# A decoder layer on one core: the first batch's q and k as products of their own, the identity as a transfer by itself, and new orders on four engines

**Profile.** The page is one execution under the profiler, slowest core; times in us unless marked ns, Lnnn a source line. Parts: engine busy times, 40 slices in busy tenths (PEclk is TensorE's granted clock), DMA queues, the critical chain, the costliest instruction groups (busy, mean ns, idle before and its releaser), DMA issues.

```text
span 133.7 us, 3197 instructions
## 1 busy us (share of the span) xinstructions
PE 123.2 (92%) x1083; PEld 95.9 (72%) x1083; DVE 106.3 (79%) x349; ACT 72.7 (54%) x230; POOL 31.0 (23%) x59
## 2 busy tenths in 40 slices
PE   6979879999987799999999999999999997899991
PEld 5635658897764687866877986687889675688891
DVE  0634898988699997797999696999689749799672
ACT  4369974999999335898620778311154632611300
POOL 8205500533361040422030222003022023020120
DMA  4999994000000000000000002000002000002002
GB/s 127 322 291 289 341 331 116 7 2 5 0 0 0 5 0 5 0 0 2 2 5 0 5 0 78 0 0 7 2 0 78 5 0 0 0 6 72 2 5 78
DMA packets 8032, 7.33 MB, mean 55 GB/s; under 512 B 2360, under 2 KB 7888, under 8 KB 7888
## 3 DMA queue, kind: packets, MB, share of 16 engines
q1 hardware_dynamic: 7296, 6.66, 16.1%
q10 hardware_dynamic: 720, 0.47, 1.1%
HBM read 6.07 MB, written 1.05 MB: 53 GB/s over the span
## 4 chain that ended last, share of the span: by engine, by line
PE 69%; DVE 12%; DMA 6%; issue 4%; ACT 4%; SPq 4%; DVEq 0%; ACTq 0%
PE ebank L1187 29%; PE chain L1187 6%; DMA rms_col<-in_L_attn_rms_w 6%; PE chain L1325 6%; PE chain L1352 4%; PE chain L1310 4%; DVE probs L913 3%; PE front L1187 3%; PE front L1403 2%; PE front L1179 2%; PE chain L1330 2%; PE chain L1179 2%; PE chain L1379 2%; DVE zb L962 1%; PE chain L1368 1%
## 5 line engine op out<-in xcount | busy, mean ns | idle before, releaser
L913 DVE TENSOR_TENSOR probs<-chain,dec 128x512 f32<-128x512 f32 x32 | 20.0, 682 | 1.5 <-PE chain L1310 1.3
L1044 DVE SCALAR_TENSOR_TENSOR acc<-ebank,gate_y,acc 128x256 f32<-128x256 f32 x38 | 16.4, 476 | 2.2 <-PE ebank L1187 2.1
L1187 PE MATMUL ebank<-w_e_hi,h3T_hi 128*128 128x512 f32 (+1 forms) x52 | 17.3, 413 | 0.7 <-DVE acc L1044 0.7
L1187 PE MATMUL ebank<-w_e_lo,h3T_hi 128*128 128x512 f32 (+1 forms) x52 | 15.9, 386 | 0.0
L1187 PE MATMUL ebank<-w_e_hi,h3T_lo 128*128 128x512 f32 (+1 forms) x52 | 15.9, 386 | 0.0
L1310 PE MATMUL chain<-qx,kT 32*128 32x256 f32 x128 | 9.2, 399 | 2.6 <-DVE probs L913 1.5
L417 POOL TENSOR_TENSOR acc<-acc,biases 128x512 f32<-128x512 f32 x4 | 5.2, 1294 | 26.1 <-DVE acc L1044 26.1
L1187 PEld LDWEIGHTS ebank<-w_e_hi,h3T_lo 128*128 128x128 f32 x52 | 9.6, 188 | 2.2
L1187 PEld LDWEIGHTS ebank<-w_e_lo,h3T_hi 128*128 128x128 f32 x52 | 9.6, 187 | 2.2
L378 POOL TENSOR_TENSOR rot_b<-qk,cst 128x128 f32<-128x128 f32 x16 | 6.9, 452 | 17.0 <-ACT qk L514 17.0
L1187 PEld LDWEIGHTS ebank<-w_e_hi,h3T_hi 128*128 128x128 f32 x52 | 8.3, 189 | 3.2 <-DVE acc L1044 1.9
(11 more groups left out here) (197 smaller groups left out, 315.0 us busy)
## 6 DMA issues: line engine op xcount, KB each, us to landing
w_e<-in_L_ffn_We SPq DMA_DIRECT2D x2, 1024.0 KB, 10.3
dec<-in_decay SPq DMA_DIRECT2D x1, 1024.0 KB, 8.2
out<-outb SPq DMA_DIRECT2D x8, 128.0 KB, 1.7
xin<-in_x SPq DMA_DIRECT2D x3, 256.0 KB, 5.7
w_qkv<-in_L_attn_Wq SPq DMA_DIRECT2D x1, 256.0 KB, 4.0
w_qkv<-in_L_attn_Wk SPq DMA_DIRECT2D x1, 256.0 KB, 5.0
w_qkv<-in_L_attn_Wv SPq DMA_DIRECT2D x1, 256.0 KB, 5.2
w_o<-in_L_attn_Wo SPq DMA_DIRECT2D x1, 256.0 KB, 6.7
```

The costliest lines, as they stand in the source:

```text
L913: nc.vector.tensor_tensor(probs[:, t, r], chain[:, r], dec[:, r], ALU.mult).then_inc(s_sc, 1)
L1044: nc.vector.scalar_tensor_tensor(out=outb[:, t, :] if last else acc[:, t, :], in0=bank, scalar=gate_y[b % 2][:, t, e:e + 1], in1=acc[:, t, ...
L1187: mm = pe.matmul(dst, a[ka][:, c, a_cols], b[kb][:, c, b_cols], start=(n == 0 and c == 0), stop=(n == 2 and c == KC - 1))
```

**Old kernel.**

- time, median of 3 runs: 135.25 us (135.09 to 136.15)
- time of the profiled execution: 135.52 us
- its span in the profile: 133.7 us
- TensorE busy: 123.2 us (92%)
- VectorE busy: 106.3 us (79%)
- ScalarE busy: 72.7 us (54%)
- GpSimd busy: 31.0 us (23%)
- TensorE busy from 0 to 10 us / 10 to 20 us: 7.79 / 8.41 us
- TensorE busy from 40 to 60 us: 17.84 us
- TensorE busy from 60 to 80 us / 80 to 100 us: 19.95 / 19.84 us
- transfers: share of the engines' time from 0 to 10 us / 10 to 20 us: 0.82 / 1.02
- granted TensorE clock in each of these stretches: 1.00

**Reference program.**

```python
def _L0_attn_ref(x, Wq, Wk, Wv, Wo, rms_w):
    q = (x @ Wq).reshape(B, T, H, D)     # B 4, T 256, H 16, D 16
    k = (x @ Wk).reshape(B, T, H, D)
    v = (x @ Wv).reshape(B, T, H, D)
    q, k = _rotary(q), _rotary(k)
    q, k, v = (t.transpose(0, 2, 1, 3) for t in (q, k, v))
    attn = _lightning_attn(q, k, v, slopes)   # chunks of 128 rows: decayed scores, and a state between chunks
    attn = _rms_norm(attn.transpose(0, 2, 1, 3).reshape(B, T, E), rms_w)
    return attn @ Wo

def _L0_xattn_ref(p, k_v, W_k, b_k, ln_gamma, ln_beta):
    kv = k_v @ W_k.T + b_k
    out = jnp.einsum('bij,bjd->bid', p, kv)
    sim = jnp.einsum('bid,bjd->bij', out, kv) * 256 ** (-0.5)
    sim = (sim - mean(sim)) * rsqrt(var(sim) + EPS) * ln_gamma + ln_beta
    return jax.nn.softmax(sim, axis=-1)

def _L0_ffn_ref(x, Wr, We, be):
    logits = jnp.einsum('bsd,de->bse', x, Wr)
    w, sel = jax.lax.top_k(logits, 2)
    gate = ...                            # softmax of the two, spread over 8 experts
    for e in range(8):
        out = out + gate[..., e:e + 1] * (x @ We[e] + be[e])

x = x + _L0_attn_ref(_layernorm(x), ...)
x = x + _L0_xattn_ref(_layernorm(x), ctx_512, ...)
x = x + _L0_ffn_ref(_layernorm(x), ...)
```

**Modification.**

- The identity matrix, the first 128 columns of `consts`, is loaded by a transfer of its own with a semaphore of its own; the transposes of batch 0 wait for that one. ScalarE waits for the rest of `consts` only in batch 0's `queries_keys`.
- Batch 0's product of q and k with 512 columns becomes two of 256 columns. The first tile's two stand ahead of the transposes of the context.
- One of the five products that keep TensorE occupied at the start moves behind the transposes of the context.
- The lists of TensorE, VectorE, ScalarE and GpSimd are put in a new order. The set of stages is the same.
- VectorE's first product of an expert in a batch waits for its own earlier additions also where it had not (batches 1 to 3).

```diff
 # ScalarE
             act.dma_start(xin[0][:, 1], x[0, P:T]).then_inc(s_x0[1], 16)
-            act.dma_start(cst[:], consts).then_inc(s_cst, 16)
+            act.dma_start(ident, consts[:, 0:C_COS]).then_inc(s_id, 16)
+            act.dma_start(cst[:, C_COS:], consts[:, C_COS:]).then_inc(s_cst, 16)
...
-            act.wait_ge(s_cst, 16)
             act.wait_ge(s_const, 6)
...
                 act.wait_ge(s_rs1, b + 1)
+                if b == 0:
+                    act.wait_ge(s_cst, 16)
...
+            x_transposed(0,0)
             high_weights(0)
-            x_transposed(0,0)
+            x_transposed(0,1)
             high_weights(1)
+            queries_keys(0,0)
             context_transposed(0)
             context_weights()
             high_weights(2)
-            x_transposed(0,1)
-            queries_keys(0,0)
+            values(0,0)
             context_sums(0)
+            center_x(1,0)
             context_centered(0)
-            center_x(1,0)
             queries_keys(0,1)
             head_queries(0,0)
             context_keys(0)
-            values(0,0)
             values(0,1)
...
 # VectorE
-                    if e:
+                    if e or b:
                         dve.wait_ge(s_exd, TILES * E * b + n - 1)
...
             x_stats(0)
             low_weights(0)
             x_stats(1)
+            low_weights(1)
             rotate(0,0)
-            low_weights(1)
             scale_wo()
             rotate(0,1)
+            low_weights(2)
             x_low(1,0)
-            low_weights(2)
             decay_scores(0,0,0)
             decay_scores(0,0,1)
+            mask_states(0)
             x_low(1,1)
-            mask_states(0)
             decay_queries(0)
             decay_scores(0,1,0)
             x_stats(2)
             decay_scores(0,1,1)
+            rotate(1,0)
             x_stats(3)
             x_low(2,0)
-            rotate(1,0)
-            rotate(1,1)
             add_squares(0,0)
...
             residual1(0)
+            rotate(1,1)
+            low_small()
+            x_low(2,1)
+            low_experts(0)
             mask_states(1)
             decay_queries(1)
-            low_small()
-            low_experts(0)
+            rotate(2,0)
             sim_variance(0)
-            rotate(2,0)
...
             add_experts(2,0)
             sim_variance(3)
+            softmax_input(3)
             add_experts(2,1)
-            softmax_input(3)
             residual2(3,0)
             residual2(3,1)
             x2_low(3,0)
+            x2_low(3,1)
             add_experts(2,2)
-            x2_low(3,1)
+            route(3)
             add_experts(2,3)
-            route(3)
...
 # TensorE
                 if b == 0:
-                    pe.wait_ge(s_cst, 16)
+                    pe.wait_ge(s_id, 16)
                     pe.wait_ge(s_xc0, t + 1)
...
+            def first_queries(t):
+                pe.wait_ge(s_h1, t + 1)
+                pe.wait_ge(s_wqkv[0], 16)
+                full_product(qk_bank(0, t)[:, 0:D], h1T_full, w_qkv, slice(t * P, (t + 1) * P), slice(0, D))
+
+            def first_keys(t):
+                pe.wait_ge(s_wqkv[1], 16)
+                full_product(qk_bank(0, t)[:, D:2 * D], h1T_full, w_qkv, slice(t * P, (t + 1) * P),
+                             slice(D, 2 * D)).then_inc(s_qk_ps, 1)
...
-            keep_clock(chain[:, 2])
             transpose_x(0,0)
             transpose_x(0,1)
+            first_queries(0)
+            first_keys(0)
+            context_weights()
             transpose_context(0)
-            context_weights()
-            project_qk(0,0)
+            keep_clock(chain[:, 2])
+            project_v(0,0)
             context_product(0)
-            project_qk(0,1)
+            first_queries(1)
+            first_keys(1)
             transpose_qk(0,0)
-            project_v(0,0)
             transpose_keys(0)
             project_v(0,1)
             transpose_x(1,0)
             scores(0,0)
             transpose_qk(0,1)
+            transpose_x(1,1)
             states(0)
             project_v(1,0)
-            transpose_x(1,1)
             scores(0,1)
             project_v(1,1)
             project_qk(1,0)
             project_qk(1,1)
             transpose_x(2,0)
-            transpose_x(2,1)
             attend(0)
...
             bias_product(2)
             expert(2,2,0)
+            transpose_x2(3,0)
+            transpose_x2(3,1)
             expert(2,2,1)
-            transpose_x2(3,0)
             expert(2,3,0)
-            transpose_x2(3,1)
+            logits(3)
             expert(2,3,1)
-            logits(3)
```

More of the change, by code:

```diff
@@ L264, in decoder_layer @@
         s_x = [sem(f"x{b}_loaded") for b in range(B)]
+        s_id = sem("identity_loaded")
         s_x0 = [sem(f"x0_tile{t}_loaded") for t in range(TILES)]
@@ L424, in _ @@
             rotary_cross(1,0)
+            x_rstd(2)
             rotary_cross(1,1)
-            x_rstd(2)
             rms_rstd(0)
@@ L432, in _ @@
             sim_rstd(0)
+            keys_for_states(2)
             rotary_cross(2,1)
-            keys_for_states(2)
+            rotary_cross(3,0)
             x2_rstd(0)
-            rotary_cross(3,0)
             rms_rstd(1)
+            keys_for_states(3)
             rotary_cross(3,1)
-            keys_for_states(3)
             x1_variance(1)
@@ L674, in _ @@
             context_keys(0)
-            values(0,0)
             values(0,1)
+            center_x(1,1)
             x_transposed(1,0)
-            center_x(1,1)
-            negate_beta()
[L680 to L686, removed]
+            x_transposed(1,1)
+            head_queries(0,1)
+            high_experts(0,0)
+            values(1,0)
+            values(1,1)
+            high_experts(1,0)
+            queries_keys(1,0)
+            center_x(2,0)
+            high_small()
+            negate_beta()
+            queries_keys(1,1)
+            high_experts(0,1)
             center_x(2,1)
-            queries_keys(1,0)
-            queries_keys(1,1)
             x_transposed(2,0)
-            x_transposed(2,1)
[L692 to L698, removed]
-            values(2,0)
-            center_x(3,1)
-            head_queries(1,1)
[L702 to L707, removed]
+            center_x(3,0)
+            attention_squares(0,0)
+            attention_out(0,0)
+            attention_squares(0,1)
+            attention_out(0,1)
+            center_x(3,1)
+            head_queries(1,0)
+            x_transposed(2,1)
+            values(2,0)
+            x1_transposed(0,0)
+            center_x1(0,0)
+            x1_transposed(0,1)
+            center_x1(0,1)
+            queries_keys(2,0)
+            keys_product(0)
+            context_transposed(1)
+            head_queries(1,1)
             values(2,1)
-            queries_keys(2,0)
             square_similarities(0,0)
@@ L718, in _ @@
             head_queries(2,0)
+            head_queries(2,1)
             x_transposed(3,1)
-            high_experts(0,1)
             softmax_exp(0,1)
-            head_queries(2,1)
+            queries_keys(3,0)
+            x2_transposed(0,0)
             square_x2(0,0)
-            x2_transposed(0,0)
             x2_transposed(0,1)
             square_x2(0,1)
-            queries_keys(3,0)
+            queries_keys(3,1)
             gate_exponent(0)
             attention_squares(1,0)
+            attention_squares(1,1)
             attention_out(1,0)
             attention_out(1,1)
-            attention_squares(1,1)
             gates_transposed(0)
-            queries_keys(3,1)
             high_experts(1,1)
+            expert_biases(0)
             x1_transposed(1,0)
-            expert_biases(0)
             x1_transposed(1,1)
@@ L746, in _ @@
             context_centered(2)
+            context_keys(2)
             values(3,0)
-            context_keys(2)
             softmax_exp(1,0)
+            values(3,1)
             softmax_exp(1,1)
             head_queries(3,0)
-            values(3,1)
             head_queries(3,1)
+            attention_squares(2,0)
             attention_out(2,0)
-            attention_squares(2,0)
             attention_squares(2,1)
+            attention_out(2,1)
             x2_transposed(1,0)
-            attention_out(2,1)
+            x2_transposed(1,1)
             square_x2(1,0)
-            x2_transposed(1,1)
             square_x2(1,1)
@@ L774, in _ @@
             gates_transposed(1)
+            expert_biases(1)
             softmax_exp(2,0)
-            expert_biases(1)
+            softmax_exp(2,1)
             attention_squares(3,0)
             attention_squares(3,1)
-            x2_transposed(2,0)
             attention_out(3,0)
             attention_out(3,1)
-            softmax_exp(2,1)
             square_x2(2,0)
+            x2_transposed(2,0)
+            square_x2(2,1)
             x2_transposed(2,1)
-            square_x2(2,1)
             x1_transposed(3,0)
             x1_transposed(3,1)
+            center_x1(3,0)
```

(87 more changed lines are left out.)

**After the run.** Run time went up by 1.3%.

The changed kernel takes 137.44 us (median of 10 runs, 137.16 to 137.79) against 135.44 us for the kernel before in the same set of runs; the ratio is 1.0132 (95% interval 1.0098 to 1.0167). It is slower by 1.3%, and the time lies outside the range of 132.8 to 136.0 us. The profiled executions were 138.19 us (span 136.4) and 135.52 us (span 133.7), so the two traces show 2.7 us of difference, some 0.7 us more than the medians.

What follows compares the result with a forecast made beforehand. TensorE, busy for 123.2 of 133.7 us, was taken as the bound, so only its gaps could be won. Start 0.2, middle 0.8 and end -0.2 gave 0.8 us off 135.25, about 134.4 us, range 132.8 to 136.0.

Steps and rivals of the forecast that it cites:

- at the end I count a loss of 0.2 us: End: softmax's input of batch 3 ahead of an expert's additions lengthens the 0.7 us wait for them; net loss 0.2 us.
- The claim that the new list can remove the wait for x2: End: putting batch 3's softmax input ahead of an expert's additions can remove TensorE's 0.4 us wait for x2.
- in the middle the new lists can win part of the gaps between 40 and 60 us; I take 0.8 us: Middle, 40 to 60 us: new lists win 0.8 us of TensorE's 2.2 us of gaps.
- the gain of the start should mostly be swallowed: 0 to 0.3 us: Start: q and k come earlier, but the chain runs through rms_col's transfer, so only 0 to 0.3 us is gained.
- The strongest way to the other side: Later rotation of batch 1's tile 1 and later additions leave TensorE waiting, some 1 us more; 136.3 us, no chance given.
- Its first condition: Batch 1: the later rotation of tile 1 leaves TensorE waiting where it had work; no size of its own.

Runs made afterwards that it cites:

- The first half of the new end alone: Kernel before with the new lists only from batch 2's attend up to batch 3's similarities, without the added wait; 136.4 to 137.84 us, ratio 1.01.

**Why the prediction was wrong.**

The change made the kernel 1.3% slower (137.44 us against 135.44), where 134.4 us, 0.6% faster, was forecast. The change was cut into three pieces, each run without the others: the new start (the identity's transfer, the two products of q and k, the lists up to the first decayed scores), the new middle (the lists up to batch 2's attend) and the new end (the rest). At full clock, against 135.5 us for the kernel before, they took 135.16, 136.41 and 137.45 us. That is about -0.3, +0.9 and +1.9 us; the sum of 2.5 is over the whole difference of 2.0. In the spans from the first to the last instruction, medians at full clock, the pieces fit better: 133.6 us before, 133.2, 134.6 and 135.2 us for the pieces, 135.9 us for the changed kernel. That is -0.4, +1.0 and +1.6 us, together 2.2 of 2.3. Below, "attend" is the group of products in each batch that applies the decayed scores to v.

**The main cause is the end, and in it a meeting of two engines.** From batch 2's attend on the changed kernel loses 1.6 of the 2.7 us by which the two traces differ, and 1.1 us of these go when the meeting is prevented. There the new VectorE list puts softmax's input of batch 3 ahead of an expert's additions, and the product for x2 (x after the cross-attention) comes directly behind those additions. GpSimd's addition of the biases waits for the same additions, so the two start at the same moment. From the changed kernel's timeline:

```profile
114.25 1.61 DVE L975 SCALAR_TENSOR_TENSOR x<-ez,rsum,x1c 128x256 f32<-128x256 f32 x1
114.29 1.29 POOL L418 TENSOR_TENSOR acc<-acc,biases 128x512 f32<-128x512 f32 x1 [3.41 <-DVE acc L1047]
...
115.92 0.44 PE L1182 MATMUL front<-cst,x 128*128 128x128 f32 x2 [0.43 <-DVE x L975]
115.97 0.48 DVE L975 SCALAR_TENSOR_TENSOR x<-ez,rsum,x1c 128x256 f32<-128x256 f32 x1
```

And from that of the kernel before:

```profile
112.04 1.28 POOL L417 TENSOR_TENSOR acc<-acc,biases 128x512 f32<-128x512 f32 x1 [3.00 <-DVE acc L1044]
...
112.60 1.01 DVE L962 CUSTOM_DVE_ANT_0 zb<-zg,nbet 128x256 f32<-128x256 f32 x1
...
114.49 0.48 DVE L972 SCALAR_TENSOR_TENSOR x<-ez,rsum,x1c 128x256 f32<-128x256 f32 x1
...
115.03 0.44 PE L1179 MATMUL front<-cst,x 128*128 128x128 f32 x2 [0.40 <-DVE x L972]
```

The same VectorE instruction takes 1.61 us beside GpSimd's and 0.48 us right after it, and TensorE, whose new list has the transposes of x2 next, stands still. With one wait added, so that GpSimd starts after both products of x2, the instruction took 0.49 us, the stretch from batch 3's attend to the end fell from 41.28 to 40.20 us (39.87 in the kernel before), and the time from 137.44 to 136.81 us. The Trainium skill, page "SBUF — State Buffer", section "Who interferes with whom", says that a VectorE instruction with two inputs in SBUF contends with a GpSimd instruction that reads SBUF, and that the order of issue decides which of them is blocked. The trace agrees that they contend: x2's product reads `ez` and `x1c` from SBUF and ended 0.28 us after GpSimd's instruction did (115.86 and 115.58 us), while the decayed scores, which read one operand from PSUM, took 0.62 us each with the same GpSimd instruction of batch 1 beside them (from 69.04 us). Which of the two was issued first the trace does not show: the one that was held has the earlier start, by 0.04 us. The kernel before has such a meeting too, where one pass of softmax's input took 1.01 us instead of 0.41; there TensorE had an expert's product to do meanwhile. The first half of the new end alone, without the meeting, cost 0.8 us in its trace: 0.58 us behind batch 3's attend, from a product that now follows at once on the copy it needs (a wait of 0.55 us) where an expert's product stood between, and 0.25 us ahead of it. The two causes overlap in part, so that they do not simply add up.

**The step "at the end I count a loss of 0.2 us".** Here the direction was right and the term mis-sized, by a factor of seven: the stretch from batch 3's attend to the end grew by 1.41 us. The sum had two named waits, for the additions and for x2. In the traces these two grew from 1.14 to 1.86 us together (0.74 and 0.40 us; afterwards 0.34, 0.93, 0.43 and 0.16 us). It had neither the meeting of the two engines nor the wait of 0.55 us for the copy. The claim that the new list can remove the wait for x2 was wrong. Counted from batch 3's attend, x2's inputs came 2.7 us earlier and x2 itself only 0.4 us, while TensorE's new list asks for it one expert's product (1.4 us) sooner.

**The step "in the middle the new lists can win part of the gaps between 40 and 60 us; I take 0.8 us".** This is the step that had the wrong sign. The gaps were partly filled: TensorE was busy for 18.37 us of that stretch instead of 17.84. But they were filled with work from just behind, an expert's product and a tile of v, and between 60 and 80 us, where it had been busy for 19.95 of 20 us, it fell to 19.21. The loss lies between the attends of batch 1 and batch 2, where the waits listed for TensorE grew from 0.3 to 1.2 us. The largest is new; it is the last of these lines, and the others show what stands ahead of it:

```profile
59.00 2.48 DVE L826 TENSOR_TENSOR w_e_lo<-w_e,w_e_hi 128x512 fp32r<-128x512 f32 x4
...
60.53 1.00 POOL L399 TENSOR_SCALAR ve<-ssq 128x2 f32<-128x2 f32 x1 [3.11 <-ACT w_qkv L609]
...
61.65 0.16 DVE L952 SCALAR_TENSOR_TENSOR sim_ve<-ssq,ve 128x2 f32<-128x2 f32 x1 [0.16 <-POOL ve L399]
...
63.80 1.15 PE L1317 MATMUL chain<-qx,kT 32*128 32x256 f32 x16 [0.71 <-DVE zg L961]
```

The scores of batch 2 wait 0.71 us for softmax's input `zg`. That needs the similarities' variance (`sim_ve`), whose sums ScalarE had ready at 61.17 us. VectorE was busy until 61.48 us with half of the low parts of the experts' weights, which the new list puts ahead of it, and waited only 0.16 us more for GpSimd's stretched step. Moved alone, these low parts cost 0.4 us. Three calls moved in TensorE's list alone (v of batch 3 forward, a transpose of q and k behind the scores of batch 2) cost 0.76 us, both in the median and in the trace: the work that stood ahead of the scores had covered waits of 0.45 us for a copy of the context's keys and of 0.41 us for v. Together the two moves cost about 1 us, not their sum. No row of the profile before stood behind the 0.8 us: it was a share of the gaps, not a reading of which wait a moved call would end.

**The step "the gain of the start should mostly be swallowed: 0 to 0.3 us".** This held. TensorE began q and k at 6.51 us instead of 8.05, but VectorE still waited for the transfer of `rms_col` (landed at 13.4 us, 13.7 before) and decayed the first scores from 16.81 us (17.1 before); it waited 2.01 us for it where it had waited 0.77. The start alone took 135.16 against 135.5 us at full clock, about the upper bound given. That the transfer landed earlier is no sure gain of the new start: with the old start it landed at 13.2 us in one profiled execution and at 13.7 us in another.

**The strongest way to the other side** was the right one in kind, with TensorE left waiting where it had work, and half right in place. Its first condition, the later rotation of batch 1's second tile, played no part that can be seen. In the traces the changed kernel reaches batch 1's attend 1.53 us later after batch 0's, and the expert's product and the two transposes that now stand between take some 1.6 us. And the new lists of the middle from batch 1's attend on, put on the new start, made the loss of the middle (136.28 against 135.16 us). Its time of 136.3 us was 1.1 us short.

The wait added to the experts' additions was not tried by itself, but no cost of it can be seen: the first addition of batch 2 started 0.10 us after the start of the instruction ahead of it both with that wait (new end alone) and without it (only its first half). What stays open is why the new end alone takes 0.3 us more outside its span than the kernel before: its medians grew by 1.9 us and its spans by 1.6 us.

**What to carry to other kernels.**

A gap of the busiest engine is worth filling only with work that is not itself the cover of a later wait: look for what the moved call stood in front of, and which wait will now be bare. When two engines are released by the same semaphore, read what both do next: if VectorE then takes two operands from SBUF while GpSimd reads there, one of them can be held for most of the other's duration (here for 1.13 of 1.29 us), and a wait that orders them by need can be faster than none. A large change of orders is best cut into pieces that leave each other's stretches as they were; three pieces located this loss.

**What the runs showed of the hardware.**

The clock at the start was not known to be at risk: the profile of the kernel before shows a granted clock of 1.00 throughout. In other executions of the same start it is not. The windows of the new middle on the old start (start:end us, length, busy time of PE, PEld, DVE, ACT and POOL; the clock is the third number from the right):

```profile
6.00:8.00 2.00, 0.61 (x3) 0.38 (x3) 0.57 (x1) 0.74 (x2) 0.00 (x0) 1.00 1.11 213
8.00:10.00 2.00, 2.00 (x3) 0.87 (x4) 1.24 (x6) 1.79 (x7) 0.00 (x0) 0.57 0.89 368
10.00:12.00 2.00, 2.00 (x7) 1.21 (x6) 0.00 (x0) 0.63 (x1) 0.00 (x0) 0.58 1.00 323
12.00:14.00 2.00, 2.00 (x8) 0.70 (x6) 1.18 (x3) 1.94 (x7) 1.25 (x3) 1.00 0.91 261
```

From 6 to 8 us TensorE was busy for 0.61 us, waiting for the context and its weight, and then it had the lower of its two levels (1.2 of 2.4 GHz) for most of four microseconds; the products of q and k of batch 0's first tile took 3.44 us instead of 1.98. Attend 0 started at 26.11 instead of 24.97 us. With the old start, 19 of the 63 executions of the kernel before had a mean clock of 0.985 to 0.987 and a median near 137.2 us instead of 135.5; of its four variants 14 of 34 executions had a clock of 0.985 to 0.988. With the new start none of 40 executions in four kernels was below 0.997, and one of 13 of the changed kernel was at 0.993 (139.25 us). Of the five profiled executions with the old start three had the drop; from 6 to 8 us TensorE was busy in them for 0.37 to 0.61 us, and for 0.95 and 1.12 us in the two without. In the windows of the new start alone TensorE is busy from 6 to 8 us:

```profile
6.00:8.00 2.00, 1.85 (x9) 1.32 (x8) 0.69 (x1) 1.23 (x4) 0.00 (x0) 1.00 1.13 238
```

The Trainium skill, page "TensorE: Matmul & The Clock Gate", says in its section "What's actually happening", of the products at the lower clock when a kernel starts, that their number differs from run to run of one kernel. Here the lower clock comes later, from 8 us on, and it too differs from run to run: 19 of 63. So the new start as a whole has a worth that no single profile shows, and the rest of the change hid it; which part of it gives this worth (q and k ahead of the context's transposes, the identity's own transfer or the moved product) was not tried.

GpSimd's blocked side was seen as well: its step on two columns of variances took 0.19 us in the kernel before, and 1.00 us where VectorE ran 2.5 us of low parts beside it (two operands in SBUF) in the changed kernel, 0.42 us with the low parts moved alone. Neither stretch cost much: in the first case VectorE waited 0.16 us for it, in the second not at all.
